# Identity products ahead of two waits on TensorE, first loads in halves on two queues, and an early load of the exponential table

## The chip, the cores and the metric

The kernel runs on one core of one Trainium2 chip. The time is the device time of one execution in microseconds (us), and the figure to beat is the median of the runs shown. The engines are PE (TensorE, matrix products), ACT (ScalarE, functions by table), DVE (VectorE), POOL (GpSimd) and SP (SyncE, which here only issues DMAs). Each engine works through its own list of instructions in order; semaphores tie the lists together.

## What is computed

One transformer layer on x of shape (2, 2048, 256): attention with 16 heads of 16 columns and linear position biases, a layer norm, a mixture of 7 experts with top-2 routing over 8 (the eighth does nothing), and a second layer norm. Cut to what matters:

```python
qkv = (x @ Wqkv + bqkv).reshape(B, L, 3, n_heads, head_dim)
q, k, v = (qkv[:, :, 0], qkv[:, :, 1], qkv[:, :, 2])
scores = einsum('bqhd,bkhd->bhqk', q, k) / sqrt(head_dim) + slopes * -|pos_q - pos_k|
out = einsum('bhqk,bkhd->bqhd', softmax(scores), v).reshape(B, L, D)
x = layernorm(x + out @ Wout + bout)
x = layernorm(x + experts(x))      # top-2 of 8, capacity 512 tokens an expert
```

## The kernel before

The program has two blocks of code, and every engine has to be done with the first before any begins the second.

The first block is `project_phase`. It takes the 4096 rows of x in 8 chunks of 512 (`NCH`, `CH`). For each chunk PE turns x by 8 transposes against the identity matrix `ident` (`transposes`, L437), ACT copies one half of the result out of PSUM (`evacuate`, L551) and DVE the other half (L633). Then PE makes q and k in four products of two halves each (`qk`, L448, product on L457) and v for four tiles of 128 rows (`values`, L461). ACT adds the bias and rounds to bf16 (`hi`, L557), DVE takes the rest (`take_rest`, L639), and the three bf16 parts of q and k go to DRAM by SP (`store_parts`). Norms of q and k (`norms`, L494) give a bound on the scores, which decides between two ways through attention.

At the program's start POOL builds `ident`. SP issues the load of the q and k columns of the weights `w` (L393, one DMA, semaphore `w_in`), then biases, slopes, router rows, output weights and v weights. ACT issues the load of the first chunk of x (`load_x(0)`), builds two tables of near biases by an exponential (`near_rows`, L572), waits for `w_in`, issues the second chunk, and evacuates the first transposes. DVE waits for `w_in`, scales the q columns of `w` (L683, first step of the semaphore `scaled`), evacuates its half (L637), and turns the biases into columns (L686 to L688, steps 2 to 4 of `scaled`). PE waits for x, transposes, waits until `scaled` is 4, and goes on to `qk(0, 0)`.

At the end of the first block DVE has the last norms, the bound, the last pieces of v and, as its last instruction, L672. PE's last one is a transpose of 16 numbers (L541). ACT's last one is a square root (`root(1)`, L584).

The second block starts with attention. Each engine loads the flag `bounded` and branches. PE then scores keys against queries in chunks of up to 1536 columns (L932), ACT takes the exponentials of a chunk (L976), DVE and POOL multiply in the near biases, and PE multiplies by v some chunks later (L956). The scores have two sets of PSUM banks, so the scoring of chunk c waits for the exponentials of chunk c - 2. Routing and the experts follow on the same engines.

The functions that load the tables of ACT are not written in the code; a load stands wherever a function follows that the table in place lacks. `t["x_in"][c]` counts the arrivals of rows of chunk c, first in `xin`, and later those that attention and the experts bring.

Of the kernel before, what the change touches and what calls it, by code (L numbers as in the profile page):

```python
# [6 lines left out]
F32 = mybir.dt.float32  # L7
# [295 lines left out]


def project_phase(nc, t, x, wqkv, bqkv, wout, bout, router_w, router_b, slopes, q_pos, k_pos, parts_dram,
                  shift_dram, z_dram, acc_dram, weights_dram, ps):

    with ExitStack() as ctx:
        def sb(name, shape, dt):
            return ctx.enter_context(nc.sbuf_tensor(name, shape, dt))  # L310
# [17 lines left out]
        square = [sb(f"square{m}", [P, CH], BF16) for m in range(4)]  # L328
        heads_of = sb("heads_of_rows", [P, 2, H], BF16)
        norm_max = sb("norm_max", [H, 2, NCH], F32)  # L330
        top_norm = sb("top_norm", [H, 2, B], F32)
# [54 lines left out]

        NEAR_AT_START = 2
        TURN_CHUNK, TURN_PIECES = 3, 4
        SHIFT_CHUNK = QG + 1

        @block.sync
        def _(sp):
            sp.dma_start(w[:, :, 0:2 * D], wqkv[:, 0:2 * D].rearrange("(k p) n -> p k n", p=P)).then_inc(w_in, 16)  # L393
            sp.dma_start(bias_rows[0:QK_BIASES, :], bqkv[0:2 * D].rearrange("(m p) -> m p", p=P)).then_inc(bias_in, 16)
            sp.dma_start(bias_rows[QK_BIASES:BIASES, :], bout.rearrange("(m p) -> m p", p=P)).then_inc(bias_in, 16)
            sp.dma_start(nslope[:, :], slopes).then_inc(slopes_in, 16)
            sp.wait_ge(router_set, 1)
# [38 lines left out]
        def _(pe):  # L436
            def transposes(c):  # L437
                pe.wait_ge(x_in[c], 16)
                if c >= 1:
                    pe.wait_ge(xT_a, c)  # L440
                    pe.wait_ge(xT_v, c)
                for k in range(2):
                    for s in range(TPC):
                        mm = pe.transpose(ps[:, k, s * P:(s + 1) * P], xin[c % 2][:, s, k * P:(k + 1) * P],
                                          t["ident"][:, :])
                    mm.then_inc(xT_mm, 1)
# [57 lines left out]

            pe.wait_ge(t["ident_done"], 2)
            transposes(0)
            pe.wait_ge(bias_in, 32)
            pe.transpose(ps[:, 5, 0:BIASES], bias_rows[:, :], t["ident"][0:BIASES, 0:BIASES]).then_inc(bias_T, 1)
            pe.wait_ge(scaled, 4)

            qk(0, 0)
            qk(0, 1)
            turn_weights()
            qk(0, 2)
            qk(0, 3)
# [24 lines left out]
            pe.wait_ge(b_step, BOUND_STEPS + 3)  # L540
            pe.transpose(ps[0:1, 0, 0:H], worst[:, :], t["ident"][0:H, 0:H]).then_inc(b_T, 1)  # L541

        @block.scalar
        def _(act):
# [63 lines left out]

            load_x(0)
            act.wait_ge(slopes_in, 16)  # L610
            act.wait_ge(dist_done, 3)
            near_rows(0, NEAR_AT_START)
            act.wait_ge(w_in, 16)
            load_x(1)
            evacuate(0)
            for n in range(NCH):
# [11 lines left out]
                mid(n, 3)  # L628
            root(1)

        @block.vector
        def _(dve):
# [48 lines left out]

            dve.wait_ge(w_in, 16)
            dve.tensor_scalar(w[:, :, 0:D], w[:, :, 0:D], HD ** -0.5, None, ALU.mult).then_inc(scaled, 1)  # L683
            evacuate(0)
            dve.wait_ge(bias_T, 1)
# [125 lines left out]
def attention_programs(nc, ctx, t, x, parts_dram, shift_dram, heads_dram, q_pos, k_pos, ps):  # L811
# [43 lines left out]
    def add_bias(pool, c):  # L855
        pool.wait_ge(t["route_w_in"], 32)
        pool.wait_ge(x_in[c], 32)
        rows = t["v"][:, c * TPC:(c + 1) * TPC, 0:D]
        bias = t["b_out"][:, :].rearrange("p (o n) -> p o n", o=1).broadcast_to([P, TPC, D])
        pool.tensor_tensor(rows, rows, bias, ALU.add).then_inc(t["biased"], 1)  # L860
# [685 lines left out]
def expert_programs(nc, ctx, t, w1_dram, w2_dram, z_rows, acc_rows, acc_dram, weight_rows, weight_dram, out_rows, ps):  # L1546

    def sb(name, shape, dt):
        return ctx.enter_context(nc.sbuf_tensor(name, shape, dt))
# [53 lines left out]
    added = sem("added")  # L1603
    sums_in, sums_there = t["x_in"], 48
    eps_done = sem("last_eps_done")
# [190 lines left out]
    def vector(dve):  # L1796
# [31 lines left out]
        def statistics(n):  # L1828
            dve.wait_ge(sums_in[n], sums_there)
            for at in range(n * TPC, (n + 1) * TPC):  # L1830
                dve.bn_stats(stats[:, at, :], sums[:, at, :]).then_inc(st_done, 1)
            dve.wait_ge(st_done, (n + 1) * TPC)
            for at in range(n * TPC, (n + 1) * TPC):
                dve.bn_aggr(mv[:, at, :], stats[:, at, :]).then_inc(mv_done, 1)
# [88 lines left out]
    def gpsimd(pool):  # L1923
# [38 lines left out]
        def replace_sums(e):  # L1962
            for n in range(NCH):
                pool.wait_ge(sums_in[n], sums_there)
            for s in range(ST):
                pool.wait_ge(late_done, (e - LATE) * ST + s + 1)
                pool.indirect_dma_start(out=acc_rows, out_offset=bass.IndirectOffsetOnAxis(
                    ap=t["slot_token"][:, e, s:s + 1], axis=0), in_=ye[e % 2][:, s, :], in_offset=None,
                    bounds_check=T + CAP - 1, oob_is_err=False).then_inc(late_sums_out, 16)
# [208 lines left out]
```

## Time and profile before

| | us |
|---|---|
| median of 3 runs | 1088.57 (1086.23 to 1089.16) |
| profiled execution | 1090.49 |
| its span, first to last instruction | 1088.8 |
| PE busy | 1032.1 (95%) |
| ACT busy | 822.2 (76%) |
| DVE busy | 434.4 (40%) |
| granted TensorE clock, mean | 0.976 |

The profiled execution took 1090.49 us, of which the span is 1088.8. The granted clock is given as a share of 2.4 GHz; TensorE has two levels, 1.2 GHz (0.50) and 2.4 GHz (1.00). A product with f32 operands appears in the trace as two instructions ("passes"): the four products of `qk(0, 0)` and `qk(0, 1)` are eight rows of L457. A transpose appears as one.

### The profile page before, as it was taken

To read this page: it belongs to the slowest core of one execution; us is meant where nothing else is said; L and a number is where in the kernel's file an instruction comes from. 1 tells how busy PE (TensorE), PEld (TensorE's weight loads), DVE (VectorE), ACT (ScalarE), POOL (GpSimd) and SP (SyncE) were. 2 spreads that over 40 slices of the span, in tenths; PEclk is the share of its full clock that TensorE was granted. 3 is DMA by queue.
4 is the path that set the end of the run, shared out by engine and by line. 5 is a ranking of instruction groups with operands and counts; after the bars stand their busy time and mean duration, and the time that the engine had idled before them with its cause. 6 is when DMAs were issued, how large, how long until landed. Compare 5 with 4: busy or idle time off the path is not lost.

```text
span 1088.8 us, 38328 instructions
## 1 busy us (share of the span) xinstructions
PE 1032.1 (95%) x16912; PEld 674.9 (62%) x16912; DVE 434.4 (40%) x1016; ACT 822.2 (76%) x832; POOL 304.7 (28%) x454
## 2 busy tenths in 40 slices
PE   7999899999999999999999999999997389999996
PEld 4555565566576675875655756757586246666665
DVE  4778333452342332225334624323257611111163
ACT  3564799999999999999999999999976154111154
POOL 2333122122121121112221521211340244654433
PEclk9999899999999999999999999999999579999999
DMA  5765312222222111112342121120209236544473
GB/s 160 226 204 166 112 56 74 61 58 71 56 63 58 50 47 44 49 43 72 92 116 59 48 79 50 50 62 23 84 12 302 46 106 179 127 112 113 115 278 128
DMA packets 76521, 104.73 MB, mean 96 GB/s; under 512 B 13742, under 2 KB 62524, under 8 KB 76348
## 3 DMA queue, kind: packets, MB, share of 16 engines
q1 hardware_dynamic: 65708, 87.94, 26.4%
q0 software_dynamic: 6080, 9.06, 4.0%
q10 hardware_dynamic: 4560, 5.19, 1.5%
q8 instruction: 136, 2.23, 0.9%
q14 instruction: 37, 0.30, 0.1%
HBM read 66.49 MB, written 31.48 MB: 90 GB/s over the span
## 4 chain that ended last, share of the span: by engine, by line
PE 48%; ACT 30%; issue 8%; DVE 2%; DMA 0%; another core or an unknown queue 0%; POOL 0%; ACTq 0%; POOLq 0%; DVEq 0%
ACT prob L976 29%; PE ps L932 15%; PE ps L956 13%; PE ps L1691 9%; PE ps L1677 8%; PE ps L1356 2%; PE ps L1665 1%; PE ps L1375 1%; DMA xe<-z_rows,slot_token 0%; ACT acc L1745 0%; POOL out_dram L1977 0%; DVE o_rec L1005 0%; ACT heads L1718 0%; ACT unused L1389 0%
## 5 line engine op out<-in xcount | busy, mean ns | idle before, releaser
L976 ACT ACTIVATE prob<-ps 128x1536 f32<-128x1536 f32 (+4 forms) x504 | 664.7, 1465 | 22.1 <-PE ps L932 20.7
L932 PE MATMUL ps<-q_stack,k_stack 99*32 99x128 bf16 (+19 forms) x8390 | 450.0, 304 | 10.8 <-ACT prob L976 7.3
L956 PE MATMUL ps<-prob,v_head 128*32 128x128 f32 (+7 forms) x7228 | 445.3, 339 | 0.7 <-DVE prob L987 0.7
L932 PEld LDWEIGHTS ps<-q_stack,k_stack 123*32 123x32 bf16 (+3 forms) x8390 | 238.7, 96 | 179.4 <-ACT prob L976 107.0
L956 PEld LDWEIGHTS ps<-prob,v_head 128*32 128x32 f32 x7228 | 251.4, 109 | 66.6 <-issue 4.6
L987 POOL TENSOR_TENSOR prob<-prob,near_bias 128x128 f32<-128x128 f32 x256 | 125.7, 495 | 530.5 <-ACT prob L976 530.2
L987 DVE TENSOR_TENSOR prob<-prob,near_bias 128x128 f32<-128x128 f32 x256 | 83.6, 334 | 430.8 <-ACT prob L976 430.5
L1005 DVE RECIPROCAL o_rec<-o_den 128x128 f32<-128x128 f32 x128 | 113.0, 922 | 0.6
L1677 PE MATMUL ps<-xeT,w 128*128 128x512 f32 x224 | 101.5, 611 | 3.9 <-DVE hT L1899 3.2
L1754 ACT ACTIVATE hT<-ps 128x512 f32<-128x512 f32 x28 | 16.7, 596 | 113.7 <-PE ps L1677 96.3
L1691 PE MATMUL ps<-w,hT 128*128 128x256 f32 x448 | 98.8, 382 | 0.0
L1691 PEld LDWEIGHTS ps<-w,hT 128*128 128x128 f32 x448 | 85.5, 192 | 11.9 <-issue 0.5
L1677 PEld LDWEIGHTS ps<-xeT,w 128*128 128x128 f32 x224 | 43.4, 195 | 57.3 <-issue 51.0
L457 PE MATMUL ps<-xT,w_qkv 128*128 128x512 f32 x128 | 62.1, 615 | 0.9 <-DVE b_out_columns L688 0.8
L564 ACT ACTIVATE split<-ps,bias_qk_columns 128x512 bf16<-128x512 f32 x32 | 22.0, 688 | 47.5 <-PE ps L457 43.1
L1899 DVE TENSOR_SCALAR hT<-ps 128x512 f32<-128x512 f32 x28 | 19.4, 692 | 87.8 <-PE ps L1677 61.8
L807 POOL TENSOR_TENSOR square<-split 128x512 bf16<-128x512 bf16 x32 | 33.6, 1050 | 66.5 <-ACT split L564 66.4
L1948 POOL DMA_INDIRECT token_sums<-ye,slot_token x20 | 31.6, 1579 | 66.0 <-DVE ye L1911 42.0
L1928 POOL DMA_INDIRECT xe<-z_rows,slot_token x28 | 28.3, 1011 | 52.4 <-DVE slot_token L1519 44.2
L457 PEld LDWEIGHTS ps<-xT,w_qkv 128*128 128x128 f32 x128 | 24.3, 196 | 24.1 <-issue 20.6
L1911 DVE TENSOR_SCALAR ye<-ps,slot_weights 128x256 f32<-128x256 f32 x20 | 9.7, 484 | 65.7 <-PE ps L1691 65.7
L643 DVE SCALAR_TENSOR_TENSOR rest<-ps,bias_qk_columns,split 128x512 f32<-128x512 f32 x32 | 24.0, 751 | 24.1 <-ACT split L564 24.0
(166 smaller groups left out, 604.1 us busy)
## 6 DMA issues: line engine op xcount, KB each, us to landing
qk_parts<-split SPq DMA_DIRECT2D x32, 384.0 KB, 3.2
w<-L_ffn_experts_inter_dram SPq DMA_DIRECT2D x7, 1024.0 KB
w<-n_L_ffn_experts_out_dram SPq DMA_DIRECT2D x7, 1024.0 KB
q_stack<-qk_parts SPq DMA_DIRECT2D x31, 192.0 KB
k_stack<-qk_parts SPq DMA_DIRECT2D x31, 192.0 KB
z_rows<-v SPq DMA_DIRECT2D x8, 516.0 KB, 9.2
xin<-in_L_attn_x_dram ACTq DMA_DIRECT2D x8, 512.0 KB, 5.1
heads<-o_out SPq DMA_DIRECT2D x128, 32.0 KB, 2.4
```

Of the source, the lines that this page charges most:

```text
L457: mm = pe.matmul(ps[:, 2 + m, :], w[:, k, m * P:(m + 1) * P], xT[n % 2][:, k, :], start=(k == 0), stop=(k == 1))
L643: dve.scalar_tensor_tensor(out=rest[m][:, :], in0=ps[:, 2 + m, :], scalar=bcol[:, m:m + 1], in1=split[m][:, 0, :], op0=ALU.add, op1=ALU.su ...
L807: pool.tensor_tensor(square[m][:, :], split[m][:, 0, :], split[m][:, 0, :], ALU.mult)\
L932: mm = pe.matmul(ps[k:k + keys, SLOT_BANKS * (c % 2) + bank, col:col + z - a], k_st[n % STACKS][0:rows, kb * P + k:kb * P + k + keys], q_s ...
L956: mm = pe.matmul(ps[32 * g:32 * g + 32, 6 + n % 2, column:column + width * times], vh[n % 2][:, kb, :], moving, start=g not in begun, stop ...
L976: act.activation(prob[:, c % RING, 0:at + z - a], ps[:, bank:bank + SLOT_BANKS, :].rearrange("p c n -> p (c n)")[:, 0:at + z - a], ACT.Exp ...
L987: eng.tensor_tensor(here, here, near[:, h, :], ALU.mult).then_inc(done, 1)
L1005: dve.reciprocal(o_rec[:, mine], o_den[:, mine]).then_inc(o_step, 1)
L1677: mm = pe.matmul(ps[:, 2 + j % 2, :], w1[par][:, k, j * P:(j + 1) * P], xeT[par][:, k, :], start=(k == 0), stop=(k == 1))
L1691: mm = pe.matmul(ps[:, 4 + s, 0:D], hT[:, j, s * P:(s + 1) * P], w2[par][:, j, :], start=(j == 0), stop=(j == FT - 1))
L1928: pool.indirect_dma_start(out=xe[e % 2][:, s, :], out_offset=None, in_=z_rows, in_offset=bass.IndirectOffsetOnAxis(ap=t["slot_token"][:, e ...
L1948: pool.indirect_dma_start(out=acc_rows, out_offset=bass.IndirectOffsetOnAxis(ap=t["slot_token"][:, e, s:s + 1], axis=0), in_=ye[e % 2][:, ...
```

## The change

It has four parts. First, PE makes 9 products of `ident` with itself into an unused piece of PSUM before the first transposes, and 7 more after L541 at the end of the block. Second, the first chunk of x is loaded as two halves, one on SP's queue and one on ACT's, and behind each half follows one half of the q and k columns of `w`. ACT's other early work moves: evacuation first, then the load of the second chunk, then the near biases; its wait for `w_in` is gone. Third, DVE evacuates the first transposes before it scales `w`, and PE waits for `scaled` 1 before `qk(0, 0)` and for 4 only before `qk(0, 2)`. Fourth, ACT takes one exponential of a column after `root(1)`, so that the table of exponentials is loaded there. The counts of `x_in[0]` grow by 16, which `rows_in` puts into all its waits.

```diff
+def rows_in(c, loads):
+    return 16 * (loads + (c == 0))
...
+        CLOCK_STEPS = 9
+        LAST_CLOCK_STEPS = 7
...
+        def load_first_x(eng, half):
+            mine = slice(half * TPC // 2, (half + 1) * TPC // 2)
+            eng.dma_start(xin[0][:, mine, :], x[mine, :, :].rearrange("t p n -> p t n")).then_inc(x_in[0], 16)
+
+        def load_first_w(eng, k):
+            eng.dma_start(w[:, k, 0:2 * D], wqkv[k * P:(k + 1) * P, 0:2 * D]).then_inc(w_in, 16)
+
         @block.sync
         def _(sp):
-            sp.dma_start(w[:, :, 0:2 * D], wqkv[:, 0:2 * D].rearrange("(k p) n -> p k n", p=P)).then_inc(w_in, 16)
+            load_first_x(sp, 1)
...
+            load_first_w(sp, 1)
...
-                pe.wait_ge(x_in[c], 16)
+                pe.wait_ge(x_in[c], rows_in(c, 1))
...
             pe.wait_ge(t["ident_done"], 2)
+            for _ in range(CLOCK_STEPS):
+                pe.matmul(ps[:, 7, 0:P], t["ident"][:, :], t["ident"][:, :], start=True, stop=True)
             transposes(0)
...
-            pe.wait_ge(scaled, 4)
+            pe.wait_ge(scaled, 1)
 
             qk(0, 0)
             qk(0, 1)
             turn_weights()
+            pe.wait_ge(scaled, 4)
...
+            pe.wait_ge(xT_v, NCH)
+            for _ in range(LAST_CLOCK_STEPS):
+                pe.matmul(ps[:, 1, 0:P], t["ident"][:, :], t["ident"][:, :], start=True, stop=True)
...
-            load_x(0)
+            load_first_x(act, 0)
+            load_first_w(act, 0)
+            evacuate(0)
+            load_x(1)
             act.wait_ge(slopes_in, 16)
             act.wait_ge(dist_done, 3)
             near_rows(0, NEAR_AT_START)
-            act.wait_ge(w_in, 16)
-            load_x(1)
-            evacuate(0)
...
             root(1)
+            act.activation(exp_ready[:, :], nslope[:, 0:1], ACT.Exp)
...
-            dve.wait_ge(w_in, 16)
+            evacuate(0)
+            dve.wait_ge(w_in, 32)
             dve.tensor_scalar(w[:, :, 0:D], w[:, :, 0:D], HD ** -0.5, None, ALU.mult).then_inc(scaled, 1)
-            evacuate(0)
```

What stands in a row on PE from the start of the program, before and now (a row is an instruction of the program, with the semaphores it waits for; `rows_in0` is `x_in[0]`). Before:

```order
L444 MATMUL ps<-ident,xin 128x128 [waits rows_in0,ident_done]
L444 MATMUL ps<-ident,xin 128x128 x7
L508 MATMUL ps<-ident,bias_rows 128x6 [waits bias_rows_in]
L457 MATMUL ps<-xT,w_qkv 128x512 [waits xT_evacuated_by_dve,xT_evacuated_by_act,scaled]
L457 MATMUL ps<-xT,w_qkv 128x512 x3
```

Nine products now stand ahead of the first transposes, and they wait for `ident` alone. With the change:

```order
L523 MATMUL ps<-ident 128x128 [waits ident_done]
L523 MATMUL ps<-ident 128x128 x8
L460 MATMUL ps<-ident,xin 128x128 [waits rows_in0]
L460 MATMUL ps<-ident,xin 128x128 x7
L526 MATMUL ps<-ident,bias_rows 128x6 [waits bias_rows_in]
L473 MATMUL ps<-xT,w_qkv 128x512 [waits xT_evacuated_by_dve,xT_evacuated_by_act,scaled]
```

On DVE at the start of the program the rows before are:

```order
L679 SCALAR_TENSOR_TENSOR distance<-near_bias 128x128 [waits dist_done]
L683 TENSOR_SCALAR w_qkv<-w_qkv 128x2x256 [waits w_qk_in]
L637 COPY xT<-ps 128x512 [waits xT_mm]
L686 TENSOR_SCALAR bias_qk_columns<-ps 128x2 [waits bias_rows_turned]
L687 COPY bias_qk_columns<-ps 128x2
```

The scaling of `w_qkv` has moved behind the copy of the transposes. With the change:

```order
L702 SCALAR_TENSOR_TENSOR distance<-near_bias 128x128 [waits dist_done]
L660 COPY xT<-ps 128x512 [waits xT_mm]
L707 TENSOR_SCALAR w_qkv<-w_qkv 128x2x256 [waits w_qk_in]
L709 TENSOR_SCALAR bias_qk_columns<-ps 128x2 [waits bias_rows_turned]
L710 COPY bias_qk_columns<-ps 128x2
```

On ACT at the change from the first block to attention the rows before are:

```order
L584 ACTIVATE bound<-norm_product 16x1 [waits bound_step]
L308 UNCONDITIONAL_BRANCH
L2092 UNCONDITIONAL_BRANCH [waits barrier_Pool_Activation_PE_DVE_SP_release]
L1226 TENSOR_LOAD bounded
L1226 ISA x2
L1227 COMPARE_AND_BRANCH
L976 ACT_TABLE_LOAD
```

The table load now stands in the first block, ahead of the barrier. With the change:

```order
L606 ACTIVATE bound<-norm_product 16x1 [waits bound_step]
L652 ACT_TABLE_LOAD
L652 ACTIVATE exp_ready<-minus_slopes 128x1
L313 UNCONDITIONAL_BRANCH
L2115 UNCONDITIONAL_BRANCH [waits barrier_Pool_Activation_PE_DVE_SP_release]
L1249 TENSOR_LOAD bounded
```

## Rows read from the trace of the kernel before

**Rows 1.** Timeline, program start: start us, length us, engine, line, operation [idle before]

```profile
0.81 0.50 ACTq L548 DMA_DIRECT2D xin<-in_L_attn_x_dram  x1
1.32 0.29 POOL L781 TENSOR_SCALAR_AFFINE_SELECT ident<-ident 128x128 f32<-128x128 f32 x1
...
5.32 0.43 DVE L683 TENSOR_SCALAR w_qkv<-w_qkv 128x512 f32<-128x512 f32 x1 [2.84 <-DMA w_qkv<-in_L_attn_Wqkv_dram]
...
6.42 1.94 PE L444 MATMUL ps<-ident,xin 128*128 128x128 f32 x8 [6.42 <-DMA xin<-in_L_attn_x_dram]
...
8.40 0.69 DVE L637 COPY xT<-ps 128x512 f32<-128x512 f32 x1 [2.65 <-PE ps L444]
...
9.34 5.64 PE L457 MATMUL ps<-xT,w_qkv 128*128 128x512 f32 x8 [0.79 <-DVE b_out_columns L688]
...
12.92 0.34 PEld L457 LDWEIGHTS ps<-xT,w_qkv 128*128 128x128 f32 x1 [0.52 <-issue]
...
13.54 0.19 PEld L457 LDWEIGHTS ps<-xT,w_qkv 128*128 128x128 f32 x1 [0.28 <-issue]
...
15.63 3.60 PE L457 MATMUL ps<-xT,w_qkv 128*128 128x512 f32 x8
...
19.07 0.95 PE L490 MATMUL ps<-w_qkv,w_outT 128*128 128x9 f32 x8
```

**Rows 2.** DMA queues (q1 SP's, q10 ACT's) over 0 to 4 us: packets, MB

```profile
q1 hardware_dynamic: 174, 0.36, 41.0%
q10 hardware_dynamic: 85, 0.09, 8.9%
```

**Rows 3.** DMA view, 0 to 10 us: GB/s in 40 equal slices

```profile
GB/s 0 0 0 0 0 0 0 57 82 49 82 188 315 315 352 332 418 389 385 381 389 361 344 324 373 340 352 356 352 270 86 49 37 29 193 287 389 381 393 311
```

**Rows 4.** Busy time by stretch: us, PE, PEld, DVE, ACT, POOL (instructions), clock, DMA share, GB/s

```profile
80.00:100.00 20.00, 20.00 (x75) 11.95 (x74) 16.72 (x31) 9.39 (x16) 7.14 (x7) 1.00 0.53 170
```

**Rows 5.** Timeline, end of the projection and start of attention

```profile
113.43 0.20 ACT L584 ACTIVATE bound<-norm_product 16x1 f32<-16x1 f32 x1 [2.21 <-DVE norm_product L667]
...
113.72 0.17 PE L541 MATMUL ps<-ident,worst 16*1 16x16 f32 x1 [0.51 <-DVE worst L765]
...
115.04 0.13 DVE L672 TENSOR_SCALAR shift<-bound 16x1 f32<-16x1 f32 x1
116.64 1.28 ACT L976 ACT_TABLE_LOAD   x1 [3.01 <-PEq L308]
...
116.79 2.75 PE L932 MATMUL ps<-q_stack,k_stack 99*32 99x128 bf16 x36 [2.90 <-issue]
...
118.31 2.79 ACT L976 ACTIVATE prob<-ps 128x1536 f32<-128x1536 f32 x2 [0.38 <-PE ps L932]
...
121.34 26.80 ACT L976 ACTIVATE prob<-ps 128x1536 f32<-128x1536 f32 x20 [0.23 <-PE ps L932]
```

**Rows 6.** Busy time by stretch around the same place, columns as in rows 4

```profile
115.00:116.00 1.00, 0.00 (x0) 0.00 (x0) 0.17 (x2) 0.00 (x0) 0.00 (x0) 0.84 0.91 305
...
122.00:123.00 1.00, 0.79 (x20) 0.31 (x16) 0.18 (x1) 1.00 (x2) 0.00 (x0) 0.74 0.47 164
```

**Rows 7.** Timeline of PE, narrow products in the routing

```profile
852.44 6.87 PE L1375 MATMUL ps<-lots,hits 128*128 128x56 bf16 x64 [5.72 <-DVE hits L1505]
```

**Rows 8.** Busy time by stretch, routing and the first expert

```profile
836.00:838.00 2.00, 1.41 (x7) 0.85 (x5) 1.34 (x13) 1.70 (x7) 0.00 (x0) 1.00 1.10 299
...
842.00:844.00 2.00, 0.00 (x0) 0.00 (x0) 1.90 (x16) 0.82 (x2) 0.00 (x0) 0.68 0.64 212
...
858.00:860.00 2.00, 1.31 (x14) 1.08 (x11) 0.58 (x4) 0.00 (x0) 0.00 (x0) 0.50 0.00 0
```

**Rows 9.** Timeline, table load of ACT in the middle of the projection

```profile
75.20 0.62 ACT L569 ACTIVATE split<-rest 128x512 bf16<-128x512 f32 x1
75.84 1.28 ACT L584 ACT_TABLE_LOAD   x1
77.14 0.20 ACT L584 ACTIVATE bound<-norm_product 16x1 f32<-16x1 f32 x1
```

**Rows 10.** Timeline, the transposes of a later chunk

```profile
36.45 1.04 PE L444 MATMUL ps<-ident,xin 128*128 128x128 f32 x8
```

**Rows 11.** Line L444 alone: one instruction's ns, shortest, median and longest

```profile
L444 PE MATMUL ps<-ident,xin x64: 272/272/448, 6.4 to 99.7; 128*128 128x128 f32 x64
```

More of the change, by code:

```diff
@@ L329, in project_phase @@
         heads_of = sb("heads_of_rows", [P, 2, H], BF16)
+        exp_ready = sb("exp_ready", [P, 1], F32)
         norm_max = sb("norm_max", [H, 2, NCH], F32)
@@ L856, in add_bias @@
         pool.wait_ge(t["route_w_in"], 32)
-        pool.wait_ge(x_in[c], 32)
+        pool.wait_ge(x_in[c], rows_in(c, 2))
         rows = t["v"][:, c * TPC:(c + 1) * TPC, 0:D]
@@ L1603, in expert_programs @@
     added = sem("added")
-    sums_in, sums_there = t["x_in"], 48
+    sums_in = t["x_in"]
     eps_done = sem("last_eps_done")
@@ L1828, in statistics @@
         def statistics(n):
-            dve.wait_ge(sums_in[n], sums_there)
+            dve.wait_ge(sums_in[n], rows_in(n, 3))
             for at in range(n * TPC, (n + 1) * TPC):
@@ L1963, in replace_sums @@
             for n in range(NCH):
-                pool.wait_ge(sums_in[n], sums_there)
+                pool.wait_ge(sums_in[n], rows_in(n, 3))
             for s in range(ST):
```

## The prediction

> **What bounds the kernel now.** I read the timeline of the program's start first. PE does nothing until x is there: its first transposes begin at 6.42 [rows 1]. The weights had landed by 5.32, where DVE scales them, so x came second, on ACT's queue. After the transposes PE waits again, for DVE's copy (8.40) and for the bias columns behind it, and begins the q and k products at 9.34 [rows 1]. These run at half rate at first: the first eight passes take 5.64 us, the next eight 3.60, and the weight loads shrink from 0.34 to 0.19 us between 12.92 and 13.54 [rows 1]. The granted clock is shown as 1.00 there, but the durations are those of the 1.2 GHz level; PE came to 2.4 GHz some 3.9 us after its products began. From then on PE is the bound of the projection: a stretch of 20 us holds 20.00 us of PE [rows 4]. What PE gains before 15 us is therefore kept to the end of the block.
>
> Second, the door between projection and attention. PE's last instruction, L541, ends at 113.89, DVE's at 115.17, and the first instructions behind the barrier run at 116.64 (ACT's table load) and 116.79 (PE) [rows 5]. PE idles 2.90 us, and in that time the clock falls: 0.84 over the stretch from 115 to 116, half level from 115.7 [rows 6]. It is back at 122.5 (0.74 in that stretch), 5.7 us after the scores began. The first exponential, at 118.31, waited for PE, not for the table (ended at 117.92); ACT is saturated only from 121.34, with 20 chunks in 26.80 us, 1.34 us each [rows 5].
>
> **Products at the start.** `ident` is ready at 1.61 [rows 1], so PE begins at about 1.7. Nine f32 products are 18 passes. Their pace is unknown; the nearest are the f32 transposes of the same shape, 8 in 1.94 us at the start, one lasting 0.448 [rows 1, 11], so (1.94 - 0.45) / 7 = 0.213 us from one to the next. 18 x 0.213 = 3.8 us: they end at 5.5. That costs something only if x is there before.
>
> **Loads.** By 4 us SP's queue had moved 0.36 MB and ACT's 0.09 MB [rows 2]; from 3 us on the two together run at 315 to 418 GB/s [rows 3]. With x first on both queues its 0.52 MB is reached at about 4.3 by the same sums. x took 6.42 us for a last packet near 5.75, so add 0.6: x is ready at 5.0 (estimate, 4.6 to 5.8). Both halves of `w` follow, another 0.52 MB at about 350 GB/s, 1.5 us: ready near 6.5. All this is covered by the products and the transposes. The second chunk of x is issued by ACT after its evacuation, at about 7.1, and is not needed for another 10 us. The table load at the start, 1.28 us, lies beside the wait for x. The near biases move behind the evacuation, with ACT free until the first q product ends. POOL waits for `scaled` 4 as before and has room.
>
> **Transposes to products.** The transposes run from 5.5 to 7.45 at the lower level (1.94). DVE copies for 0.69 with 0.08 overlapped, then scales for 0.43 [rows 1]: `scaled` is 1 at about 8.55, and `qk(0, 0)` starts at 8.6 instead of 9.34, a gain of 0.75. The bias columns and router means run behind it, under the 3.5 us of the first eight passes. If the clock is up by then, those take 3.5 instead of 5.6 us, a gain of 2.1. Sum at the start: 2.85 us. The bounds: with the clock up already during the transposes they take 1.04 [rows 10], another 0.9 us; with the clock rising only 3.9 to 5.7 us after the q products begin, as it did in the two places above, the 2.1 is gone and up to 0.7 more, which leaves 0.05 to 0.75.
>
> **The door.** Seven products are 14 passes; at full clock the transposes' pace is (1.04 - 0.27) / 7 = 0.11 us [rows 10, 11]. They run from 113.85 to about 115.5, past DVE's 115.17: the block ends 0.35 us later, or not at all later if the barrier doesn't wait for PE's last results. ACT's root ends at 113.63; a table load 1.28 and an activation of one column 0.20 [rows 5, 9] end at 115.15, level with DVE, at no cost. PE then idles about 1.6 us instead of 2.90, so I expect the clock to stay up: it fell 1.8 us after PE's last end here, and 5.3 us after it at 837.4, with 842 to 844 at 0.68 [rows 6, 8]. The first scores then take 0.76 instead of 1.52 us, the table is there, and the first exponential is at 116.79 + 0.35 + 0.76 = 117.9. At 1.34 a chunk the third begins at 120.6 instead of 121.34: a gain of 0.75 (1.1 without the delay). ACT was saturated from there, so it is kept. If the clock falls all the same, the preloaded table alone buys nothing, and the delay remains: -0.35.
>
> **Sum.** 2.85 + 0.75 = 3.6 us. Against the profiled execution that is 1090.49 - 3.6 = 1086.9; it lay 1.9 above the median of the runs, so 1088.57 - 3.6 = 1085.0.
>
> **A rule weighed.** The trace has PE busy for 6.87 us with 64 narrow products while the clock stayed at 0.50 [rows 7, 8], so that PE is busy is not enough to raise it. The Trainium skill, in "TensorE: Matmul & The Clock Gate", Part 4 on transposes, says that a transpose doesn't count as busy for the clock gate in the way a product does. By that rule the first transposes would not hold the clock between identity and q products, and the sum would be that of the second rival below.
>
> The Trainium skill's "ScalarE: Activation LUTs", section "What ACT_TABLE_LOAD costs", gives 1.28 us and a drain of 1.38 beside it. Here the load followed the activation before it within 0.02 us and the root followed it within 0.02 [rows 9], so the trace shows the first and not the second; with a drain, by an estimate from that page, ACT would end at 116.5, which is the fifth rival below.
>
> **Rivals.** First: the clock falls at the door in spite of the seven products. For it: it fell after only 1.8 us last time, and about 1.6 remain. Against: PE was scarcely at work for the 0.5 us before L541 either, which now precedes 1.65 us of products. 2.85 - 0.35 = 2.5: 1086.1.
>
> Second: the clock is not up for the first q products, because identity products and transposes don't raise it or hold it over the 1.1 us for which PE waits for DVE. For it: rows 7. Against: those are bf16 products of 56 columns, these f32 products of 128, and no row shows the latter alone. Start 0.4, the middle of its bounds, door 0.75: 1087.4.
>
> Third: both, 0.4 - 0.35: 1088.5, no change.
>
> Fourth, the slower side: the identity products don't overlap, since all write one piece of PSUM. The place is both waits. A pass would cost its whole 0.448 and 0.272 us [rows 11]: 18 x 0.448 = 8.1, so the transposes begin at 9.8 instead of 6.42, a loss of 3.4, less 2.1 if the clock is then up; and 14 x 0.272 = 3.8, so PE leaves the door at 117.7, 2.5 after DVE, less 1.1 for the clock. Together 2.7 slower: 1091.3. It decides at the start from (6.42 - 1.7) / 18 = 0.26 us a pass. Against it: narrow products into one piece of PSUM went through at 6.87 / 64 = 0.107 each [rows 7].
>
> Fifth: the table load costs ACT more at the door than in the middle of the projection. Each us past DVE's 115.17 delays the door by one; at twice its 1.28, ACT ends at 116.4, 1.3 past DVE. With the clock up that is 1.1 - 1.3 = -0.2 at the door: 2.65, or 1085.9. Against it: rows 9, where it cost 1.30 from the activation before to the root.
>
> **How the numbers follow.** Forecast 0.52, first rival 0.16, second 0.18, third 0.06, fourth 0.04, fifth 0.04. Best case: 0.9 from an early clock and 0.35 from a free door, 4.85, or 1083.7; and the clock's rise came earlier in the profiled start (3.9 us) than at attention (5.7), so other executions of the kernel before may lose up to 0.6 more; with half the spread of its runs, 1.5, partly used, the low end is 1082.3. The high end takes in the third rival, 1088.4. About 0.3%, 3.3 us, is what a measurement here can tell from no change. The forecast's 3.6 lies close to it: three quarters of its chance go to faster, with a third of the first rival, half of the fifth and a little of the second: 0.5. The fourth gives slower: 0.04. The rest is 0.46.
>
> **What would show it.** In the profile after: identity products at 1.7 to 5.5 with 0.21 us between passes; transposes at 5.5; q products at 8.6, eight in 3.6 us; PE idle at the door for about 1.6 us with the clock at 1.00 throughout; no table load behind the barrier, and the first exponential 1.1 us after PE's first score or sooner, the next without gaps. It is wrong if the eight passes take over 5 us, if the clock reads 0.50 after the door, or if x is ready only after 6.

## The result, and the profile after

The changed kernel takes 1083.72 us, the median of 20 runs (1082.82 to 1087.11), against 1088.3 for the kernel before in 20 runs beside them (1085.84 to 1091.6). The ratio is 0.9961, with a 95% interval of 0.9953 to 0.9968: faster by some 4.2 us. The profiled execution took 1083.24, of which the span is 1081.5.

The page's busy times and its clock in 40 slices (27 us each):

```profile
PE 1028.6 (95%) x16944; PEld 677.8 (63%) x16944; DVE 433.7 (40%) x1016; ACT 822.0 (76%) x833; POOL 304.2 (28%) x454
...
PEclk9999999999999999999999999999999589999998
```

PE has 32 instructions more than before (18 passes and 14) and is still busy 3.5 us less, 1028.6 instead of 1032.1: work that ran at half rate now runs at full rate.

The program's start, from the timeline; columns as in [rows 1]:

```profile
1.65 3.67 PE L523 MATMUL ps<-ident 128*128 128x128 f32 x18 [1.65 <-POOL ident L804]
...
5.16 1.04 PE L460 MATMUL ps<-ident,xin 128*128 128x128 f32 x8
...
6.24 0.69 DVE L660 COPY xT<-ps 128x512 f32<-128x512 f32 x1 [3.76 <-PE ps L460]
...
6.84 0.42 DVE L707 TENSOR_SCALAR w_qkv<-w_qkv 128x512 f32<-128x512 f32 x1
...
7.32 3.70 PE L473 MATMUL ps<-xT,w_qkv 128*128 128x512 f32 x8 [0.96 <-DVE w_qkv L707]
...
10.95 0.29 PE L489 MATMUL ps<-ident,router_rows 9*128 9x9 f32 x2
```

The eighteen passes end at 5.32, and the first transposes follow at once: they take 1.04 us, as those of a later chunk do [rows 10], not the 1.94 of [rows 1]. The q products begin at 7.32 instead of 9.34, and eight of them take 3.70 us instead of 5.64. The router's transposes, the next thing on PE, begin at 10.95. In the kernel before they began at 14.92:

```profile
14.92 0.29 PE L473 MATMUL ps<-ident,router_rows 9*128 9x9 f32 x2
```

The queues over 0 to 4 us; columns as in [rows 2]:

```profile
q10 hardware_dynamic: 305, 0.33, 26.7%
q1 hardware_dynamic: 282, 0.26, 21.2%
```

0.59 MB has moved by 4 us, against 0.45 in [rows 2], and ACT's queue now carries over half of it.

The end of the projection and the start of attention; columns as in [rows 5]:

```profile
109.13 0.20 ACT L606 ACTIVATE bound<-norm_product 16x1 f32<-16x1 f32 x1 [2.21 <-DVE norm_product L690]
...
109.35 1.28 ACT L652 ACT_TABLE_LOAD   x1
...
109.52 1.83 PE L563 MATMUL ps<-ident 128*128 128x128 f32 x14
...
110.64 0.20 ACT L652 ACTIVATE exp_ready<-minus_slopes 128x1 f32<-128x1 f32 x1
110.74 0.13 DVE L695 TENSOR_SCALAR shift<-bound 16x1 f32<-16x1 f32 x1
...
112.69 1.50 PE L955 MATMUL ps<-q_stack,k_stack 99*32 99x128 bf16 x36 [1.34 <-issue]
...
113.57 9.51 ACT L999 ACTIVATE prob<-ps 128x1536 f32<-128x1536 f32 x7 [2.73 <-PE ps L955]
```

PE idles 1.34 us instead of 2.90, and the clock reads 1.00 in every stretch from 109 to 123 us. The 36 score products take 1.50 instead of 2.75. ACT's first exponential begins 0.88 us after PE's first score (1.52 before), and seven run without a gap.

This pair of executions differs by 7.3 us in span. From the start to the last square root it is 4.3 (113.43 against 109.13); from there to the last exponential 0.8 (690.8 against 690.0); from there to the first of the 64 hits products of the routing [rows 7] nothing (48.2 both); and from that product to the end 2.2 (236.4 against 234.2). The last piece is code that the change does not touch. There, while PE still had work, the clock fell twice in the kernel before; the second time is the stretch from 890 on, columns as in [rows 4]:

```profile
890.00:892.00 2.00, 2.00 (x4) 0.53 (x2) 0.00 (x0) 2.00 (x5) 0.00 (x0) 0.63 0.00 0
...
896.00:898.00 2.00, 2.00 (x7) 1.65 (x7) 0.00 (x0) 2.00 (x5) 0.00 (x0) 0.67 0.00 0
```

and once in the profiled execution after:

```profile
836.00:838.00 2.00, 0.00 (x0) 0.00 (x0) 1.56 (x16) 1.70 (x3) 0.00 (x0) 0.87 0.47 151
...
870.00:872.00 2.00, 2.00 (x4) 0.86 (x3) 0.00 (x0) 1.51 (x4) 1.39 (x3) 0.60 0.04 6
```

Up to the end of PE's last product (1080.3 and 1070.6) this piece took 227.9 us before and 223.3 after; behind it, where PE has no work left, it took 8.5 and 10.9. So the second fall is not all that differs there: the end, without PE, took 2.4 us of it back. The start and the door together are 5.1 us of the 7.3.

### The profile page after: what moved, and what is told of

Read it like the earlier page. It is cut to its first block and busy times, and to the rows that moved or that the text cites. A ratio compares the mean times of both kernels' runs of the same rounds, so it can differ in the third digit from the quotient of the medians.

```text
span 1081.5 us, 38394 instructions
## 1 busy us (share of the span) xinstructions
PE 1028.6 (95%) x16944; PEld 677.8 (63%) x16944; DVE 433.7 (40%) x1016; ACT 822.0 (76%) x833; POOL 304.2 (28%) x454
## 5 line engine op out<-in xcount | busy, mean ns | idle before, releaser
L955 PE MATMUL ps<-q_stack,k_stack 99*32 99x128 bf16 (+18 forms) x8390 | 448.4, 303 | 10.6 <-ACT prob L999 8.7
L482 PE MATMUL ps<-w_qkv,xT 128*128 128x265 f32 x128 | 33.4, 388 | 0.0
```

Of the source, the lines that this page charges most:

```text
L482: mm = pe.matmul(ps[:, 6 + s % 2, 0:DX], xT[n % 2][:, k, s * P:(s + 1) * P], w[:, k, 2 * D:3 * D + EXTRA], start=(k == 0), stop=(k == 1))
L955: mm = pe.matmul(ps[k:k + keys, SLOT_BANKS * (c % 2) + bank, col:col + z - a], k_st[n % STACKS][0:rows, kb * P + k:kb * P + k + keys], q_s ...
```

## The experiments

Three questions: what of the start belongs to the identity products and what to the loads and the new order; whether the products at the door keep the clock and what that is worth; what the early table gives. The times of one whole kernel spread over 2.3 to 7.0 us, more than most of these pieces, and much of that spread lies behind attention (below). So some kernels are cut: attention ends them, routing and experts are left out, and they write no output. These "cut" kernels spread over 0.4 to 4.4 us. The kernels were measured in several groups, each with the kernel before beside it, whose median was 1088.0 to 1089.0; a ratio is to the kernel before of the same group, and whole kernels of different groups are better compared by it than by their medians.

This table gathers, from the timeline and the clock by stretch of each profiled execution, when the q products begin, how long eight of them take, when the router's transposes begin (the end of the start), the time from the last square root of the projection to the last exponential of attention, and from when to when the clock was down around attention's start (all us).

| kernel | median | q products | eight passes | router | root to last exp | clock down |
|---|---|---|---|---|---|---|
| before | 1088.3 | 9.34 | 5.64 | 14.92 | 690.8 | 115.7-122.5 |
| after | 1083.72 | 7.32 | 3.70 | 10.95 | 690.0 | not |
| no_start_products | 1085.59 | 7.75 | 6.49 | 14.18 | 690.1 | not |
| no_door_products | 1083.68 | 7.80 | 3.70 | 11.43 | 691.6 | 114.8-121.7 |
| no_early_table | 1085.87 | 8.53 | 3.70 | 12.16 | 690.8 | 116.3-119.8 |
| before_and_start_products | 1086.3 | 8.59 | 5.40 | 13.92 | 691.0 | 114.9-121.7 |
| cut_before | 820.29 | 9.50 | 6.59 | 16.02 | 690.6 | 117.8-121.2 |
| cut_after | 817.26 | 8.03 | 3.70 | 11.66 | 691.7 | 118.8-122.2 |
| cut_no_start | 819.93 | 8.06 | 5.79 | 13.79 | 692.4 | 118.1-124.9 |
| cut_no_door | 816.53 | 7.90 | 3.70 | 11.53 | 691.0 | 111.7-118.5 |
| cut_transposes | 816.9 | 8.06 | 3.70 | 11.69 | 691.6 | 118.9-122.3 |
| cut_fill_scores | 815.12 | 7.81 | 3.67 | 11.41 | 690.1 | not |
| fill_all_waits | 1083.7 | 8.39 | 3.67 | 11.99 | 690.2 | not |
| fill_scores | 1084.48 | 7.11 | 3.67 | 10.71 | 690.5 | not |

### The products at the start left out

```diff
-        CLOCK_STEPS = 9
+        CLOCK_STEPS = 0
```

> The changed kernel without the 9 products at the start; all else stays. Theory (the products bring the clock up before the q products): x is ready at about 4.5 us, its last packets on both queues having moved before 4. The transposes run at the lower level, 4.5 to 6.45, DVE copies and scales until 7.5, the q products begin at 7.6 instead of 7.32 and take 5.6 to 6.2 us for eight passes instead of 3.7, so the router transposes begin at 13.2 to 13.8 instead of 10.95. The time is 2.2 to 2.9 us above the changed kernel's. Rival (the loads alone give the start's gain): q products at 6.7 to 7.6 at full rate, within 0.5 us of the changed kernel.

Measured: 1085.59 (1082.64 to 1086.18, 9 runs), ratio 0.9963 (0.9950 to 0.9977). PE's start in its timeline:

```profile
4.69 1.94 PE L460 MATMUL ps<-ident,xin 128*128 128x128 f32 x8 [4.69 <-DMA xin<-in_L_attn_x_dram]
...
7.75 6.49 PE L473 MATMUL ps<-xT,w_qkv 128*128 128x512 f32 x8 [0.92 <-DVE w_qkv L707]
...
14.18 0.29 PE L489 MATMUL ps<-ident,router_rows 9*128 9x9 f32 x2
```

x is ready at 4.69, so in the changed kernel the transposes wait for the last pass, not for x. Without the products the q passes run at half rate again and the router comes 3.2 us later than in the changed kernel. The door of this execution was as good as the changed kernel's. The ratio doesn't show the 3.2 us: it is 0.9963 here and 0.9961 with the products. In the two profiles the part behind attention took 231.5 us here and 234.2 in the changed kernel, which hides most of it. What they are worth has to be read from the profiles and the cut kernels.

### The products at the door left out

```diff
-        LAST_CLOCK_STEPS = 7
+        LAST_CLOCK_STEPS = 0
```

> The changed kernel without the 7 products at the end of the projection; the early table load stays. Theory (they hold the clock): the clock reads 0.50 within 2 us of PE's last instruction, the first scores take 1.5 us instead of 0.9, the block ends 0.2 us earlier because PE is no longer last, and the third chunk's exponentials begin 0.7 to 0.9 us later: 0.6 to 0.9 us slower than the changed kernel. Rival (the table load gave the gain there): no difference above 0.2 us in the distance from the block's end to the third chunk.

Measured: 1083.68 (1082.52 to 1084.8, 6 runs), ratio 0.9949 (0.9932 to 0.9965). The clock fell, at 114.84, and from the root to the last exponential it took 691.6, 1.6 more than in the changed kernel's profile. Yet the time is no longer than the changed kernel's, by median or by ratio (0.9949 against 0.9961, with intervals that overlap): either the door's gain isn't there in most executions, or the part behind attention hides it. The cut kernels below bear on that.

### The early table left out

```diff
             root(1)
-            act.activation(exp_ready[:, :], nslope[:, 0:1], ACT.Exp)
```

> The changed kernel without the exponential after the last square root, so that the table is loaded behind the barrier. Theory: with the clock up the scores are done before the table is: the load begins 0.15 us before PE's first score and takes 1.28, so the first exponential comes 1.15 us after the first score instead of 0.88, a loss of 0.25 to 0.3 us, too little for the medians, to be read in the profile. Rival (a table load costs more than its 1.28): 1 us or more.

Measured: 1085.87 (1084.18 to 1088.83, 12 runs), ratio 0.9973 (0.9961 to 0.9985). Its timeline at the start of attention:

```profile
113.59 1.28 ACT L998 ACT_TABLE_LOAD   x1 [3.14 <-PEq L313]
...
113.81 1.50 PE L954 MATMUL ps<-q_stack,k_stack 99*32 99x128 bf16 x36 [1.35 <-issue]
...
114.88 2.79 ACT L998 ACTIVATE prob<-ps 128x1536 f32<-128x1536 f32 x2
```

The first exponential comes 1.07 us after the first score, against 0.88 with the early load: 0.2 us is what the table gives in these two profiles, as PE's scores at the full clock (1.50) take longer than the load (1.28). The median lies 2 us above the changed kernel's, by the ratios 1.3 with intervals that overlap, and the profile does not say why: its start happened to be 1.2 us later, the clock fell at the door, and it fell a second time behind attention, as in the kernel before. What of the difference is the table stays open.

### The products at the start alone, on the kernel before

```diff
             pe.wait_ge(t["ident_done"], 2)
+            for _ in range(9):
+                pe.matmul(ps[:, 7, 0:P], t["ident"][:, :], t["ident"][:, :], start=True, stop=True)
             transposes(0)
```

> The kernel before with the 9 products at the start and nothing else of the change. Theory (the clock, once up, survives a wait of about 1.2 us): products from 1.65 to 5.2, x at 6.4, transposes 1.04 us long, q products at 8.4, eight passes in 3.6 to 3.7, router transposes at 12.0 instead of 14.92: 2.9 us faster than the kernel before. Rival (the wait for x, or the transposes, let the clock fall again): eight passes in 5 us or more, at most 1 us faster.

Measured: 1086.3 (1083.33 to 1089.27, 12 runs), ratio 0.9974 (0.9962 to 0.9985).

```profile
1.65 4.16 PE L507 MATMUL ps<-ident 128*128 128x128 f32 x18 [1.65 <-POOL ident L783]
6.51 1.09 PE L444 MATMUL ps<-ident,xin 128*128 128x128 f32 x8 [0.70 <-DMA xin<-in_L_attn_x_dram]
...
8.59 5.40 PE L457 MATMUL ps<-xT,w_qkv 128*128 128x512 f32 x8 [0.83 <-DVE b_out_columns L690]
```

The products raise the clock: the transposes take 1.09. But x comes only at 6.51, after 0.70 us of idling, and the q passes, after 0.83 more, took 5.40 us again. In this execution the router came 1.0 us earlier than in the kernel before. The granted clock was 1.00 up to 8 us, 0.76 over 8 to 10 and 0.50 over 10 to 12, so it fell just after the q passes had begun. What PE's rows have here and not in the changed kernel is the 0.70 us of waiting for x; that it cost the clock is likely, not shown. The profiled execution was the slowest of the twelve, too. By the ratio this kernel is some 2.8 us faster than the kernel before, so that the products need the loads is shown for this execution, and not for most.

### The cut kernels: start and door apart

Before and after, without routing and experts:

```diff
-                    route[1](pe)
-                    experts[1](pe)
+                    pass
```

and so for the other engines; the wait for what the experts store goes too.

> The kernel before with routing and experts left out, so that it ends with attention; its output is not written. It serves as the base for the three kernels beside it. Theory (the routing and expert part, which the change doesn't touch, brings most of the spread from run to run): about 810 us, with a spread of less than 3 us between its fastest and slowest runs, against some 6 us for the whole kernel. Rival (the spread comes from the projection and attention): a spread of 4 us or more.

> The changed kernel with the same parts left out. Theory (start 3.4 to 4.3 us, door 0.8 to 1.8 us): 4.2 to 5.5 us below cut_before, with a median difference that is steadier than that of the whole kernels. Rival (part of the 4.6 us of the whole kernels came from the later part by chance): 3 us or less.

Measured: 820.29 (819.78 to 822.03) and 817.26 (816.07 to 818.5), 5 runs each. The difference is 3.0, less than the whole kernel's 4.6 between medians, as the rival of the second expectation had it. In both the profiled execution is the median one, and the table takes the 3.0 apart: the router comes 4.4 us earlier, and from the root to the last exponential it takes 1.1 longer.

> The changed kernel without the start products, cut the same way. Theory: 2 to 3.5 us above cut_after, as the router transposes came 3.2 us later in the profile of the whole kernel. Rival (they gain nothing over a median, as the whole kernels' ratios of 0.9963 and 0.9961 would say): within 0.7 us of cut_after.

> The changed kernel without the 7 door products, cut the same way. Theory (the clock falls in or shortly behind the wait at the door in most runs and costs 0.8 to 1.8 us, less 0.2 because PE isn't last at the barrier): 0.5 to 1.6 us above cut_after. Rival (the clock falls in neither or in both as often): within 0.4 us of cut_after.

Measured: 819.93 (816.82 to 821.25) without the start's products, 816.53 (816.4 to 816.81) without the door's, 5 runs each. Without the start's products the median is 2.7 us higher. Their profiles, both of the median execution, put 2.1 of it at the start (router 13.79 against 11.66) and 0.7 into attention, where the clock was down for longer. The five runs of each overlap: the fastest without the products took 816.82. In the whole kernel's profiles the start differs by 3.2. So the products are worth 2 to 3 us.

Those at the door are worth nothing here: the median is 0.7 lower without them, inside the spread of cut_after. Part of the reason is how often they keep the clock. The mean granted clock of the run is 0.995 or 0.996 in all five runs of cut_fill_scores (below), whose profile has no fall at attention's start. Two of cut_after's five read so, at 816.07 and 816.59 us; the other three read 0.991 to 0.993, at 817.26 to 818.5. All five of cut_no_door read 0.991 or 0.992. So the products seem to keep the clock in some executions only, and those in which they don't are slower than the runs without them. The rest of the reason is in the clock by stretch. First cut_after, columns as in [rows 4]:

```profile
114.00:115.00 1.00, 1.00 (x32) 0.51 (x24) 0.82 (x5) 0.41 (x1) 0.00 (x0) 1.00 0.00 0
115.00:116.00 1.00, 0.21 (x4) 0.00 (x0) 1.00 (x3) 1.00 (x2) 0.00 (x0) 1.00 0.17 25
116.00:117.00 1.00, 0.84 (x20) 0.39 (x20) 0.86 (x3) 1.00 (x2) 0.00 (x0) 1.00 1.03 123
117.00:118.00 1.00, 0.56 (x16) 0.33 (x16) 0.00 (x0) 1.00 (x2) 0.46 (x1) 1.00 0.38 115
118.00:119.00 1.00, 0.49 (x20) 0.22 (x12) 0.24 (x1) 1.00 (x2) 0.00 (x0) 0.88 0.26 78
...
120.00:121.00 1.00, 1.00 (x12) 0.34 (x8) 0.00 (x0) 0.77 (x2) 0.00 (x0) 0.50 0.51 148
121.00:122.00 1.00, 1.00 (x24) 0.52 (x20) 0.00 (x0) 0.76 (x1) 0.17 (x1) 0.50 0.18 74
122.00:123.00 1.00, 1.00 (x30) 0.74 (x25) 0.00 (x0) 0.39 (x1) 0.29 (x1) 0.92 0.33 111
```

Then cut_no_door:

```profile
111.00:112.00 1.00, 0.00 (x0) 0.00 (x0) 0.44 (x3) 0.41 (x2) 0.00 (x0) 0.83 0.62 210
...
116.00:117.00 1.00, 0.85 (x20) 0.53 (x20) 0.29 (x1) 1.00 (x2) 0.00 (x0) 0.50 0.95 98
117.00:118.00 1.00, 1.00 (x20) 0.28 (x16) 0.00 (x0) 0.77 (x2) 0.46 (x1) 0.50 0.44 135
118.00:119.00 1.00, 0.79 (x16) 0.22 (x8) 0.00 (x0) 1.00 (x1) 0.00 (x0) 0.76 0.43 119
```

Without the door's products the clock falls in the barrier, and a part of its time down is spent on the wait, before the scores begin at 113.13. With them the clock lives through the barrier, and falls 5 us into attention, where PE waits for ACT between chunks (busy 0.21 to 0.84 of a stretch). Down it meets the first products with v beside the scores, and ACT starves: busy 0.77, 0.76, 0.39 in three stretches. From the root to the last exponential that is 691.7, against 691.0 with the early fall, 690.6 in cut_before, and 690.0 in the profile after, which has no fall. So the products postpone the fall, and mostly to a dearer place. Counted from the last square root, the clock fell after 2.0 to 4.8 us in the five executions without the door's products, which took 690.6 to 691.6. With them, and nothing put into attention's waits, it fell after 5.9 to 8.7 us in four (cut_after, cut_no_start, cut_transposes, no_early_table), which took 690.8 to 692.4, and not at all in two (after, no_start_products). Where exactly it falls varies without them too: in no_door_products it fell only after the scores had begun, and that execution is the one with 691.6.

PE's busy shares in these stretches don't tell the execution that kept its clock from the one that lost it. The profile after, which kept it, with the same work 1.0 us earlier:

```profile
114.00:115.00 1.00, 0.19 (x4) 0.00 (x0) 1.00 (x3) 1.00 (x2) 0.00 (x0) 1.00 0.07 25
115.00:116.00 1.00, 0.84 (x20) 0.39 (x20) 0.83 (x3) 1.00 (x2) 0.00 (x0) 1.00 0.20 70
116.00:117.00 1.00, 0.58 (x16) 0.33 (x16) 0.00 (x0) 1.00 (x2) 0.46 (x1) 1.00 0.71 193
117.00:118.00 1.00, 0.49 (x22) 0.18 (x14) 0.26 (x1) 1.00 (x2) 0.00 (x0) 1.00 0.17 49
```

Shares of 0.19 to 0.84 here and 0.21 to 0.84 there: the one fell, the other not. The Trainium skill, "TensorE: Matmul & The Clock Gate", Part 1, says of the clock's rise that its moment varies from run to run, since what the gate looks at runs freely and doesn't start anew with the kernel. Taken over to the fall, which is an inference, that would let two executions with the same shares part ways. The two profiles agree with it; they don't show it to be the cause.

### Transposes in place of the products

The cut kernel with 18 transposes where the start has 9 products:

```diff
-            for _ in range(CLOCK_STEPS):
-                pe.matmul(ps[:, 7, 0:P], t["ident"][:, :], t["ident"][:, :], start=True, stop=True)
+            for _ in range(2 * CLOCK_STEPS):
+                pe.transpose(ps[:, 7, 0:P], t["ident"][:, :], t["ident"][:, :])
```

> cut_after with 18 transposes of the identity matrix in place of the 9 products at the start, so the same number of passes of the same shape. Theory (by the Trainium skill's TensorE: Matmul & The Clock Gate, Part 4, a transpose doesn't count for the clock): 18 passes at 0.21 us, ending at 5.5; transposes of x at 5.5, 1.9 us long; q products at 8.5, eight passes in 5.5 to 6.5 us; router transposes at 14 or later; like cut_no_start, 2 to 3 us above cut_after. Rival (passes are passes): router transposes at 11 to 12.2, within 0.7 us of cut_after.

Measured: 816.9 (815.0 to 817.39, 5 runs), no different from cut_after's 817.26 in view of the spread.

```profile
1.64 4.10 PE L523 MATMUL ps<-ident 128*128 128x128 f32 x18 [1.64 <-POOL ident L804]
5.53 1.41 PE L460 MATMUL ps<-ident,xin 128*128 128x128 f32 x8
...
8.06 3.70 PE L473 MATMUL ps<-xT,w_qkv 128*128 128x512 f32 x8 [0.97 <-DVE w_qkv L707]
```

The q passes run at full rate, 3.70 us for eight, with nothing ahead of them but transposes. The rule of the Trainium skill, "TensorE: Matmul & The Clock Gate", Part 4, that a transpose doesn't count as busy for the clock gate, doesn't hold for these f32 transposes.

### Identity products in the waits of attention's first chunks

If it is the waits of the first chunks in which the clock is lost, filling them keeps it. Seven products go behind the scores of chunks 1 to 3, and DVE scales `w` before it copies the transposes:

```diff
-            evacuate(0)
             dve.wait_ge(w_in, 32)
             dve.tensor_scalar(w[:, :, 0:D], w[:, :, 0:D], HD ** -0.5, None, ALU.mult).then_inc(scaled, 1)
+            evacuate(0)
...
+        def fill(times):
+            for _ in range(times):
+                pe.matmul(ps[:, 7, 0:P], t["ident"][:, :], t["ident"][:, :], start=True, stop=True)
...
+            fill({1: 3, 2: 2, 3: 2}.get(c, 0))
```

> cut_after with two edits: DVE scales the weights before it evacuates the first transposes, and PE makes 3, 2 and 2 identity products behind the scores of chunks 1, 2 and 3 of attention, where it waits for ACT. Theory (in cut_after the clock fell 5 us into attention, while PE waits for ACT between scores, and the distance from the last square root to the last exponential was 691.7 us instead of the 690.0 of an execution without a fall): no fall from the door to 130 us, that distance at 690 to 690.3; q products begin 0.3 to 0.4 us earlier; 0.8 to 2.2 us below cut_after, with a spread under 1.5 us. Rival (the clock falls there for another reason than the waits, or the products delay the scores): a fall in the profile, or a distance above 691; no gain beyond 0.4 us.

Measured in the cut kernel: 815.12 (815.03 to 816.31, 5 runs), 2.1 below cut_after, or 1.3 by the ratios of the means, 0.7495 and 0.7507, as the two stand in different groups.

```profile
114.65 0.94 PE L987 MATMUL ps<-ident 128*128 128x128 f32 x6
115.61 0.84 PE L955 MATMUL ps<-q_stack,k_stack 111*32 111x512 bf16 x20
116.38 0.71 PE L987 MATMUL ps<-ident 128*128 128x128 f32 x4
```

```profile
117.00:118.00 1.00, 1.00 (x18) 0.55 (x18) 0.00 (x0) 1.00 (x1) 0.43 (x1) 1.00 0.38 119
118.00:119.00 1.00, 1.00 (x20) 0.71 (x23) 0.29 (x1) 1.00 (x2) 0.00 (x0) 1.00 0.18 66
```

The fall is gone, and from the root to the last exponential it is 690.1, 1.6 less than in cut_after. Its start was 0.25 us earlier as well (router 11.41 against 11.66); the scaling waited for `w` until 6.29, so the new order on DVE brought little.

> The whole changed kernel, with identity products behind the scores of attention's chunks 1, 2 and 3 (3, 2 and 2 of them), where TensorE waits for ScalarE, and with VectorE's scaling of w ahead of its first copy of x. In the cut kernel this took 2.1 us off the median (815.12 against 817.26) and the fall of the clock out of attention's start. Theory that the fall inside attention costs the whole kernel as much: 1.0 to 2.1 us below the changed kernel, 1081.6 to 1082.7, with about 690 us from the last square root to the last exponential. Rival, that the part behind attention, where the clock changes at other moments from execution to execution, hides or takes it, as where routing's waits were filled too (1083.7): 1083 to 1084.

The same in the whole kernel: 1084.48 (1081.52 to 1087.63, 12 runs), ratio 0.9967 (0.9952 to 0.9983). The clock stayed up at the door here too, and 690.5 us passed from the root to the last exponential. The time is none the less no better than the changed kernel's, 1083.72 and 0.9961: what the cut kernel gained does not show in the whole one.

> The whole changed kernel with the two edits of cut_fill_scores, and identity products in the waits of the routing and ahead of the first expert: 10 before the products of the hits, 10 behind them, 2 and 5 between the first expert's transposes, 2 behind them. Theory (the lower clock there costs half of its length): 512-column expert products at 0.43 us a pass from the first one on instead of 0.85 for some 5 us, no second fall around 890 us; with the 1 to 2 us of cut_fill_scores that is 3.5 to 6 us below the changed kernel: 1078 to 1080. Rival (the waits there are the bound, the products come late or the clock falls again between them): 1081.5 to 1083.

This one also fills PE's waits in the routing and in the first expert (29 products, 58 passes): 1083.7 (1082.4 to 1086.11, 12 runs), ratio 0.9964 (0.9951 to 0.9977), no gain either. There the clock rose and fell again by turns (up around 848 and from 861 to 867, down between and after), and from the first hits product to the end it took 233.4, within what the executions without such products show.

Much of the whole kernel's spread comes from the part behind attention. Its code is the same in seven of the eight whole kernels profiled, and from the first hits product to the end it took 231.5 (no_start_products), 231.6 (no_door_products), 234.2 (after), 234.6 (fill_scores), 235.9 (no_early_table), 236.3 (before_and_start_products) and 236.4 (before). The last three are the ones with a second fall of the clock, near 890. Up to PE's last product they took 225.0, 225.0 and 227.9, the four others 222.3 to 223.3. But behind that product, where PE has no work left, the seven took between 8.5 and 11.8 us: PE's clock is not the only thing that varies. These 4.9 us exceed every door term, which is why the door is read from the cut kernels. Why the second fall came in some executions, and whether the whole kernel's gain (4.6 us between medians) is 1.6 us larger than the cut one's 3.0 for that reason, was not tried.

## Why the prediction was right or wrong

The total: 1085.0 forecast, 1083.72 measured, inside the range. Taken one by one:

**Identity products at the start.** 18 passes at 0.213 us, ending at 5.5: in the eight executions that had them with the new loads, the transposes behind them began at 5.16 to 5.66. The fourth rival (no overlap, 0.448 a pass) is out.

**Loads.** x ready at 5.0, between 4.6 and 5.8: 4.69 and 5.00 in the two executions in which the transposes waited for it. So the products, ending at 5.3 to 5.9, cost the transposes up to about 1 us there, and gave more back. That the products need x this early is likely from before_and_start_products, and not shown.

**Start, sum 2.85.** Too small. The router's transposes came at 14.92 and 16.02 without any part of the change, at 14.18 and 13.79 with the loads and the order but without products, and at 10.7 to 12.2 in the eight executions with loads and products, 11.5 on the mean. That is 1.5 us for loads and order and 2.5 for the products, 4.0 together. Two terms were mis-sized. The q products begin at 7.1 to 8.5, not 8.6, mostly since the transposes took 1.04 to 1.86 us in those eight, not 1.94; with the clock up from their first, as in the profile after, 1.04 (put into the bounds as 0.9 more). And the kernel before can lose more there than its profile showed: eight passes took 5.64 us in it and 6.59 in cut_before (put into the best case as up to 0.6 more).

**The second rival** (the clock not up for the first q products) is out: 3.67 to 3.70 us for eight passes in all nine executions with products or transposes ahead and the loads changed. What it feared, q passes without the clock, did come about in the profile of before_and_start_products, where PE waited for x as well.

**The door, sum 0.75.** This is the step that failed: "so I expect the clock to stay up" took the barrier for the only place where it could be lost. It did stay up through the barrier, the delay was 0.2 us instead of 0.35, and in the profiled execution the 0.8 us were there. But in cut_after, cut_no_start, cut_transposes and no_early_table the clock fell in the first chunks of attention, and by the medians the seven products give -0.7 (cut) and 0.0 (whole kernel), both within the noise. The first rival's door, -0.35, lies between these, but by another mechanism: it had the clock fall in the barrier, at the price of the delay, where it falls later, at the price of a starved ACT. That the waits in the first chunks are the place is shown by filling them: no fall in three of three profiles, a mean clock of 0.995 or 0.996 in all five cut runs, and 1.3 to 2.1 us in the cut kernel, of which its start is 0.25. In the whole kernel no gain shows.

**The table.** "The preloaded table alone buys nothing" while the clock is down was not tried alone; with the clock up it gives 0.2 us. The fifth rival (it costs more at the door) is out: square root at 109.13 for 0.20, load at 109.35 for 1.28, exponential at 110.64, while DVE ended at 110.87. The drain of 1.38 us that the Trainium skill's "ScalarE: Activation LUTs", section "What ACT_TABLE_LOAD costs", puts beside a load isn't there.

So the forecast came near the time by two errors of opposite sign, which is luck: a start that was worth about 1 us more and a door that was worth 0.75 to 1.5 less. The cut kernels' 3.0 lie 0.6 below the forecast's 3.6, the whole kernel's 4.6 lie 1.0 above it, and the 1.6 between them stay open. One slip in the range: its high end, 1088.4, was meant to take in the third rival, which the same sums put at 1088.5.

## What to carry to other kernels

Work that costs nothing, put into a wait to keep the clock, pays where real work at full rate follows at once and goes on, as at the start here (2 to 3 us); and what the work behind it needs should be there when it ends. Before a stage that itself begins with waits, as attention does while its pipeline fills, it may only move the fall to a place where more hangs on it: look at the clock some microseconds past the door, not only in it. When the times of a kernel spread by more than the piece in question is worth, cut off what the piece doesn't touch and measure there.

## What was not expected

A fall of the clock with PE at work: in cut_after it went down at 118.76, 5 us after the scores had begun, with PE busy for 0.21 to 0.84 of each of the four stretches up to it, and a profile with the same shares kept it. A later fall cost more than an earlier one of twice the length: 3.4 us down in cut_after and 691.7 to the last exponential, 6.8 us down in cut_no_door and 691.0. And the untouched part behind attention took 231.5 to 236.4 us between executions of kernels in which its code is the same, of which the end without any work on PE varied by 3.3.
